# A 512-column second product with the residual one block later, small passes on GpSimd, and a reordered opening

### What is the reference?

```python
emb = silu(t) @ ada_w + ada_b;      shift, scale, gate_msa = split(emb, 3)
norm = where(m, layernorm(x) * (1 + scale) + shift, 0)
fwd = gelu(norm @ ssm_w1 + ssm_b1) @ ssm_w2 + ssm_b2        # exact gelu
bwd = the same with bwd_w1, bwd_b1, bwd_w2, bwd_b2           # flips cancel
x = x + gate_msa * where(m, fwd + bwd, 0)
ff_ada = silu(t) @ ffada_w + ffada_b;  shift_mlp, scale_mlp, gate_mlp = split(ff_ada, 3)
ff_norm = layernorm(x) * (1 + scale_mlp) + shift_mlp
return x + gate_mlp * (gelu_tanh(ff_norm @ ff_w1 + ff_b1) @ ff_w2 + ff_b2)
```

### Which lines change?

From block 2 to block 13 the second product multiplies the high part of the hidden chunk with the high and the low second weights side by side in one 512-column matmul, and with the low part of the hidden chunk in one of 256 columns. A tile then has two sums, in two banks of `ps_o` and in the third and fourth chunk's banks of `ps_h`; ScalarE copies one of them out and VectorE adds them. The gate and the gated bias are two passes over the whole block on GpSimd, there are two `gated` buffers, and the residual comes one step later. Blocks 0, 1, 14 and 15 keep the form of before. Negated mean and variance plus epsilon move from VectorE to GpSimd. In the opening the loads are in another order, the second embedding's two rows are made before block 0's first product, and some copies move between VectorE and ScalarE.

```diff
-        gated = sb("gated", [P, BW])
+        gated = [sb(f"gated{q}", [P, BW]) for q in range(2)]
+        side = [sb(f"side{j}", [P, D]) for j in range(2)]
-        w2_hi = [sb(f"w2_hi{f}", [P, HC, D], F32R) for f in range(2)]
-        w2_lo = [sb(f"w2_lo{f}", [P, HC, D], F32R) for f in range(2)]
+        w2s = [sb(f"w2_split{f}", [P, HC, 2, D], F32R) for f in range(2)]
+        w2_hi = [w2s[f][:, :, 0, :] for f in range(2)]
+        w2_lo = [w2s[f][:, :, 1, :] for f in range(2)]
+        wide_psum = (ps_o[:, 0:2, :], ps_o[:, 2:4, :],
+                     ps_h[:, 2, :].rearrange("p (m d) -> p m d", d=D), ps_h[:, 3, :].rearrange("p (m d) -> p m d", d=D))
...
# SyncE: loads of the opening
             load_ada(0, 0, 1, ada_w, s_ada0)
-            for h in range(2):
-                load_weights(w1[0], ssm_bwd_w1, h, s_w1l[0])
+            load_ada(1, 0, 1, ffada_w, s_ada[1])
+            load_weights(w1[0], ssm_bwd_w1, 0, s_w1l[0])
...
-            load_ada(1, 0, 2, ffada_w, s_ada[1])
-            for h in range(2):
-                load_weights(w2[0], ssm_bwd_w2, h, s_w2l[0])
             load_x(1, 1)
+            load_ada(1, 1, 2, ffada_w, s_ada1)
+            load_weights(w1[0], ssm_bwd_w1, 1, s_w1l[0])
             load_ada(0, 2, 3, ada_w, s_adag[0])
             load_ada(1, 2, 3, ffada_w, s_adag[1])
             load_x(2, 0)
+            for h in range(2):
+                load_weights(w2[0], ssm_bwd_w2, h, s_w2l[0])
...
# GpSimd
             def reciprocal_std(b, q):
+                pool.wait_ge(s_aggr, b + 1)
+                nc.gpsimd.tensor_tensor(vare[q][:], mv[q][:, :, 1], eps4[:], ALU.add).then_inc(s_var, 1)
+                nc.gpsimd.tensor_tensor(negm[q][:], mv[q][:, :, 0], minus4[:], ALU.mult).then_inc(s_negm, 1)
                 pool.wait_ge(s_var, b + 1)
...
+            def times_gate(b, q, f):
+
+                upd = gated[q][:].rearrange("p (t d) -> p t d", d=D)
+                pool.wait_ge(s_gated, NT * b + NT)
+                nc.gpsimd.tensor_tensor(upd, upd, gate[f].unsqueeze(1).broadcast_to([P, NT, D]),
+                                        ALU.mult).then_inc(s_mult, 1)
+
+            def add_gated_bias(b, q, f):
+                upd = gated[q][:].rearrange("p (t d) -> p t d", d=D)
+                pool.wait_ge(s_mult, b - (WIDE0 - 1))
+                nc.gpsimd.tensor_tensor(upd, upd, gateb[f][:].unsqueeze(1).broadcast_to([P, NT, D]),
+                                        ALU.add).then_inc(s_upd, 2)
...
# ScalarE: the copy, at the end of each step
+            def low_part(b, t):
+
+                act.wait_ge(s_o, NT * b + (t + 1))
+                nc.scalar.activation(side[t % 2][:], wide_psum[t][:, 1, :], ACT.Copy).then_inc(s_side, 1)
...
+                if not last:
+                    for t in range(NT):
+                        if t >= 2:
+                            act.wait_ge(s_gated, NT * (i - 1) + (t - 1))
+                        low_part(i - 1, t)
...
# VectorE
+            def join(b, q, t):
+                if t == 0:
+                    dve.wait_ge(s_res, b - 1)
+                dve.wait_ge(s_side, NT * (b - WIDE0) + (t + 1))
+                nc.vector.tensor_tensor(gated[q][:, t * D:(t + 1) * D], wide_psum[t][:, 0, :],
+                                        side[t % 2][:], ALU.add).then_inc(s_gated, 1)
...
-                g_low(i, q, 0)
-                g_low(i, q, 1)
-                residual(i - 2, fprev[0])
-                g_low(i, q, 2)
-                g_low(i, q, 3)
-                if not last:
-                    n_low(i + 1, 1 - q)
-                gate_half(i - 1, fprev[1], 0)
+                for c in range(HC):
+                    g_low(i, q, c)
+                n_low(i + 1, 1 - q)
+                residual(i - 3, 1 - q, fres)
                 if not tail:
                     scale_rows(i + 2, fnext)
-                gate_half(i - 1, fprev[1], 1)
+                else:
+                    residual(i - 2, q, fres)
+                for t in range(NT):
+                    join(i - 1, 1 - q, t)
...
# TensorE
+                if after_wide and c >= 2:
+                    pe.wait_ge(s_gated, NT * (i - 2) + (c + 1))
...
+            def wide_product(b, q, f):
+
+                pe.wait_ge(s_ghi, HC * b + HC)
+                pe.wait_ge(s_gated, NT * b)
+                for t in range(NT):
+                    if t >= 2:
+                        pe.wait_ge(s_glo, HC * (b + 1) + (t + 1))
+                    for c in range(HC):
+                        nc.tensor.matmul(wide_psum[t], g_hi[q][:, c, t * P:(t + 1) * P], w2s[f][:, c, :, :],
+                                         start=(c == 0), stop=False)
+                pe.wait_ge(s_glo, HC * b + HC)
+                for t in range(NT):
+                    for c in range(HC):
+                        ins = nc.tensor.matmul(wide_psum[t][:, 0, :], g_lo[q][:, c, t * P:(t + 1) * P],
+                                               w2_hi[f][:, c, :], start=False, stop=(c == HC - 1))
                     ins.then_inc(s_o, 1)
...
             bias_row(1, 0)
+            embed(embed_rows(1)[0], 1, 0, s_ada[1], biased=True)
             pe.wait_ge(s_id, 1)
-            keep_warm(WARM[1])
             transposes(0, early=True, first=True, tiles=range(HEAD))
+            bias_row(1, 1)
             transposes(0, early=True, first=True, tiles=range(HEAD, NT))
-            embed(embed_rows(1)[0], 1, 0, s_ada[1], biased=True)
+            embed(embed_rows(1)[1], 1, 1, s_ada1, biased=True).then_inc(s_emb, 1)
...
-            bias_row(1, 1)
-            embed(embed_rows(1)[1], 1, 1, s_ada[1], biased=True).then_inc(s_emb, 1)
             transposes(1, early=True)
```

More of the change, by code:

```diff
@@ L37 @@
 EPS = 1e-6
+WIDE0 = 2
 HEAD = 2
@@ L41 @@
 CONDB = 8
-WARM = (6, 3)
+WARM = 7
 ONES = 32
@@ L101, in build @@
         mhalf = sb("mhalf", [P, NT])
+        eps4 = sb("eps4", [P, NT])
+        minus4 = sb("minus4", [P, NT])
         rstd = [sb(f"rstd{q}", [P, NT]) for q in range(2)]
@@ L112, in build @@
         s_ada0 = sem("ada_shift_loaded")
+        s_ada1 = sem("ffada_scale_loaded")
         s_adag = [sem(f"ada_gate_loaded{f}") for f in range(2)]
@@ L141, in build @@
         s_var = sem("variance_ready")
+        s_negm = sem("negated_mean_ready")
         s_stat = sem("stats_ready")
@@ L164, in build @@
         s_gated = sem("gated_ready")
+        s_side = sem("low_part_of_tile_copied")
+        s_mult = sem("update_times_gate_ready")
         s_upd = sem("update_ready")
@@ L251, in _ @@
             nc.gpsimd.memset(mhalf[:], -0.5).then_inc(s_const, 1)
+            nc.gpsimd.memset(eps4[:], EPS).then_inc(s_const, 1)
+            nc.gpsimd.memset(minus4[:], -1.0).then_inc(s_const, 1)
             nc.gpsimd.memset(ident[:], 0.0).then_inc(s_id0, 1)
@@ L261, in neg_mean_rstd, with add_bias @@
             def neg_mean_rstd(b, q):
+                pool.wait_ge(s_negm, b + 1)
                 pool.wait_ge(s_rstd, b + 1)
                 nc.gpsimd.tensor_tensor(nmr[q][:], negm[q][:], rstd[q][:], ALU.mult).then_inc(s_nmr, 1)
-            def add_bias(b, f, j):
-                half = gated[:, 2 * j * D:(2 * j + 2) * D].rearrange("p (t d) -> p t d", d=D)
-                pool.wait_ge(s_gated, 2 * b + (j + 1))
+            def add_bias(b, q, f, j):
+                half = gated[q][:, 2 * j * D:(2 * j + 2) * D].rearrange("p (t d) -> p t d", d=D)
+                pool.wait_ge(s_gated, NT * b + (2 * j + 2))
                 nc.gpsimd.tensor_tensor(half, half, gateb[f][:].unsqueeze(1).broadcast_to([P, 2, D]),
                                         ALU.add).then_inc(s_upd, 1)
+            def times_gate(b, q, f):
[8 more added lines that the diff above has]
+                                        ALU.add).then_inc(s_upd, 2)
             def add_shift(b, f):
@@ L298, in _ @@
                                     ALU.mult).then_inc(s_silu, 1)
-            pool.wait_ge(s_const, 1)
+            pool.wait_ge(s_const, 3)
             reciprocal_std(0, 0)
@@ L302, in _, with step @@
             split_lo(w1_lo[0], w1[0], w1_hi[0], 0, s_whi, 1)
-            split_lo(w1_lo[0], w1[0], w1_hi[0], 1, s_whi2, 1)
-            split_lo(w2_lo[0], w2[0], w2_hi[0], 0, s_whi, 2)
+            split_lo(w1_lo[0], w1[0], w1_hi[0], 1, s_whi, 2)
             reciprocal_std(1, 1)
             add_shift_tail(1)
-            split_lo(w2_lo[0], w2[0], w2_hi[0], 1, s_whi, 3)
-            def step(i, q, fprev, fnext, tail=False, split=None):
-                add_bias(i - 2, fprev[0], 1)
+            split_lo(w2_lo[0], w2[0], w2_hi[0], 0, s_whi, 3)
+            split_lo(w2_lo[0], w2[0], w2_hi[0], 1, s_whi, 4)
+            def step(i, q, fprev, fnext, plain=False, tail=False, split=None):
+                if plain:
+                    add_bias(i - 2, q, fprev, 1)
+                else:
+                    times_gate(i - 2, q, fprev)
+                if not tail:
+                    reciprocal_std(i + 2, q)
+                    neg_mean_rstd(i + 2, q)
+                if not plain:
```

(167 more changed lines are left out.)

1 line of the change is left out of this document (removed).

### What did one profiled run look like?

How to read it: one execution, slowest core, us unless ns; L and a number is a source line. 1 busy time by engine, 2 the same in 40 slices (tenths; PEclk the granted TensorE clock), 3 DMA queues, 4 the chain that set the end, 5 groups by cost and what they waited for, 6 DMA issues and landing times.

```text
span 211.3 us, 3690 instructions
## 1 busy us (share of the span) xinstructions
PE 205.9 (97%) x1321; PEld 184.7 (87%) x1321; DVE 176.1 (83%) x370; ACT 133.9 (63%) x233; POOL 124.4 (59%) x96
## 2 busy tenths in 40 slices
PE   7899999999999999999999999999999999999993
PEld 3578898998989899898989899898989989898993
DVE  7799999899799897899999897979889796462645
ACT  4369687929578494968779292956839294735400
POOL 3466385658391925949593946839294774617140
PEclk9999999999999999999999999999999999999999
DMA  6998830000000000000000000020202002020205
GB/s 203 343 405 286 275 121 0 5 0 0 0 3 0 3 0 0 0 0 0 3 0 0 0 5 0 0 102 2 99 0 99 0 16 83 0 99 0 99 3 199
DMA packets 5201, 12.96 MB, mean 61 GB/s; under 512 B 706, under 2 KB 1090, under 8 KB 5188
## 3 DMA queue, kind: packets, MB, share of 16 engines
q1 hardware_dynamic: 5042, 12.72, 16.4%
q10 hardware_dynamic: 146, 0.07, 0.2%
HBM read 8.60 MB, written 4.19 MB: 61 GB/s over the span
## 4 chain that ended last, share of the span: by engine, by line
PE 94%; DMA 2%; DVE 1%; SPq 1%; issue 0%; DVEq 0%
PE ps_o L792 43%; PE ps_h L774 42%; PE ps_n L757 7%; DMA adaw<-ada_w 2%; PE ps_o L737 2%; PE ps_n L792 1%; PE ps_h L737 1%; DVE norm L582 0%; SPq L209 0%; DVE norm L637 0%; DVE norm L633 0%; DVE gated L718 0%; PE ps_o L731 0%; DVE X L724 0%; SPq L199 0%
## 5 line engine op out<-in xcount | busy, mean ns | idle before, releaser
L269 POOL TENSOR_TENSOR gated<-gated,gateb 128x512 f32<-128x512 f32 x30 | 49.1, 1637 | 60.5 <-DVE gated L550 60.4
L439 ACT ACTIVATE ps_h<-ps_h,cond 128x512 f32<-128x512 f32 x64 | 42.3, 661 | 53.1 <-PE ps_h L774 50.3
L792 PE MATMUL ps_o<-w_hi,g_hi 128*128 128x256 f32 x252 | 72.4, 287 | 0.0
L792 PE MATMUL ps_o<-w_hi,g_lo 128*128 128x256 f32 x252 | 71.3, 283 | 0.0
L792 PE MATMUL ps_o<-w_lo,g_hi 128*128 128x256 f32 x252 | 71.3, 283 | 0.0
L774 PE MATMUL ps_h<-n_hi,w_hi 128*128 128x512 f32 x128 | 50.2, 392 | 0.0
L774 PE MATMUL ps_h<-n_hi,w_lo 128*128 128x512 f32 x128 | 50.0, 391 | 0.0
L792 PEld LDWEIGHTS ps_o<-w_lo,g_hi 128*128 128x128 f32 x252 | 48.4, 192 | 0.1
L792 PEld LDWEIGHTS ps_o<-w_hi,g_hi 128*128 128x128 f32 x252 | 48.3, 192 | 0.1
L792 PEld LDWEIGHTS ps_o<-w_hi,g_lo 128*128 128x128 f32 x252 | 48.3, 192 | 0.0
L543 DVE TENSOR_TENSOR g_lo<-ps_h,g_hi 128x512 fp32r<-128x512 f32 x64 | 42.2, 682 | 7.0 <-ACT g_hi L442 6.7
(11 more groups left out here) (72 smaller groups left out, 196.6 us busy)
## 6 DMA issues: line engine op xcount, KB each, us to landing
X<-x SPq DMA_DIRECT2D x7, 512.0 KB, 5.6
y<-X SPq DMA_DIRECT2D x7, 512.0 KB, 2.6
w<-ssm_bwd_w SPq DMA_DIRECT2D x4, 256.0 KB, 5.6
w<-ff_w SPq DMA_DIRECT2D x4, 256.0 KB, 6.3
adaw<-ada_w SPq DMA_DIRECT2D x3, 256.0 KB, 4.9
X<-x SPq DMA_DIRECT2D x2, 256.0 KB, 3.1
adaw<-ffada_w SPq DMA_DIRECT2D x1, 512.0 KB, 5.7
b2s<-b SPq DMA_DIRECT2D x1, 384.0 KB, 8.0
```

The costliest lines, as they stand in the source:

```text
L269: nc.gpsimd.tensor_tensor(half, half, gateb[f][:].unsqueeze(1).broadcast_to([P, 2, D]), ALU.add).then_inc(s_upd, 1)
L439: nc.scalar.activation(ps_h[:, c, :], ps_h[:, c, :], func, bias=b1s[:, f * HC + c:f * HC + c + 1]).then_inc(s_gelu, 1)
L792: ins = nc.tensor.matmul(dst, g[:, c, t * P:(t + 1) * P], w[:, c, :], start=(c == 0 and n == 0), stop=(c == HC - 1 and n == 2))
```

### How fast was the old version?

| what | value |
|---|---|
| time, median of three | 213.0 us |
| the profiled execution: time, span | 213.13 us, 211.3 us |
| TensorE (PE) busy | 205.9 us, 97% |
| VectorE (DVE) busy | 176.1 us, 83% |
| ScalarE (ACT) busy | 133.9 us, 63% |
| GpSimd (POOL) busy | 124.4 us, 59% |
| chain that ended last | PE 94%, DMA 2%, DVE 1% |
| low part of a hidden chunk (g_lo), VectorE, mean | 682 ns, 64 times |
| low part of a normalised half block (n_lo), VectorE, mean | 680 ns, 32 times |
| gating of one tile from PSUM, VectorE | 417 ns |
| shift of a whole block, GpSimd, mean | 2406 ns, 13 times |
| granted TensorE clock, whole span | 0.998 of full |

### Did it help?

Run time stayed within half a per cent, down by 0.31%.

The changed kernel takes 212.61 us (median, 212.20 to 213.22) against 213.19 us for the kernel before in the same runs; the ratio of the runs is 0.9969, with a 95% interval of 0.9954 to 0.9983. It is faster by some 0.6 us, where 2.8 us were forecast (213.0 to 210.2).

A forecast was written before the change was run, and what follows sets the result against it. TensorE was taken to bound the kernel. Wide second products −2.9 us, the opening −0.8 and the join loop +0.8 summed to about 210.1 us; the forecast said 210.2 us, range 208.6 to 212.6.

The forecast's parts named there:

- TensorE bounds the kernel without a hole between the blocks: Where the change acts, TensorE has no hole between two blocks and is 94% of the span's chain of waits.
- The wide form saves 0.24 us in each of twelve blocks: Second product: 32 of 48 matmuls become 16 of 512 columns, 5.59 us in all; about 2.9 us less over twelve blocks.
- The opening saves 0.8 us: Bias row and second embedding leave the space between block 0's first product and block 1's transposes; 0.8 us counted.
- The loop of the joins: Next first product's third chunk waits for the third join: 8.6 us against TensorE's 9.1; 0.8 us charged for eight masked steps.
- The strongest way to the other side: Join loop some 0.6 us longer than TensorE's in eight masked steps, 512-column matmuls saving little: about 214 us; slower 0.14.
- the rivals: Explanations of the loss tested later: ScalarE's splits delay the joins, the turn to the second half, wide matmuls save nothing; no chances given.

### Why the prediction failed

The prediction was 210.2 us, made of 2.9 us less on TensorE's second products, 0.8 us less in the opening and 0.8 us more for a new loop in which TensorE waits for VectorE's joins (the adds of a tile's two sums). The kernel took 212.61 us, 0.6 us less than before: the wide product gave 2.3 us, the opening some 0.6, and some 2.5 were lost again (from the timelines, good to a few tenths). The main cause of that loss, and of the missed forecast: in two steps GpSimd splits the second half's weights beside VectorE's masked residual (four passes, one to a tile, that add the gated update to x), the residual grows from 1.66 to 3.94 and 4.68 us, the joins come late, and TensorE, which may not overwrite the third chunk's bank before the third join, loses 2.5 us. With the same splits moved to before the first residual the kernel took 210.2 us on a chip where the changed kernel took 213.01 us.

Step by step:

- TensorE bounds the kernel without a hole between the blocks: right for the kernel before. After the change it has two, of 0.40 and 1.26 us of waiting.
- The wide form saves 0.24 us in each of twelve blocks, 2.9 us: right in kind, the size was off. A step fell from 12.10 to 11.91 us, and twelve such steps give 2.3 us. The sixteen wide matmuls of a block averaged 0.234 us and not 0.228, as the first eight, right behind the transposes, took 1.93 us and only the second eight 1.81.
- The opening saves 0.8 us: the space between block 0's and block 1's first products fell by 0.84 us (9.52 to 8.68), but block 0's began 0.27 us later in the profile after (12.15 in place of 11.88), and 0.59 us was left at block 3. In the profiles of the runs that place varied from 11.64 to 12.45 us, so the size is known to a few tenths only.
- The loop of the joins costs 0.8 us over the eight masked steps: this is the step that failed. It named the right chain, residual, scaling, joins, third chunk, but took the residual at its mean of 0.59 us a pass in every step. That mean is of no pass: half of them took 0.476 us or less, and the longest 1.52. The loop, counted from the end of a first product to the third join, was put at 8.6 us; undisturbed it took 7.3 (62.59 to 69.93 us in the profile after), and 0.7 us of the difference is the residual, 1.66 us and not 2.36. So an undisturbed step has slack: the third join ended at 69.93 us and the third chunk began at 71.79, so 1.9 us and not a few tenths. The two disturbed steps exceeded it: the residual was longer by 2.28 and 3.02 us, less 1.9 that leaves 0.4 and 1.1, and TensorE waited 0.40 and 1.26. The term was 0.8 us for eight steps and measured 2.5 in two: 2.2 in the two first products, and 0.3 in the second product of the second one's step, where the late joins also pushed back ScalarE's table load for the other gelu.
- The strongest way to the other side was said to be that loop, slowed by GpSimd, in eight steps and to 214 us. The mechanism was the right one; it struck in two steps, and came to 212.6.
- That the kernel with the splits moved took just the 210.2 us of the forecast is luck: there the loop cost nothing, not 0.8 us, and the wide form gave 2.3 us, not 2.9.

How the rivals fell: with ScalarE's splits alone moved away the kernel took 212.6 us, with first products of 5.87 and 7.08 us in the two stalled blocks (6.16 and 7.01 with the change as it is); with GpSimd's pairs of splits moved two steps earlier as well it took 212.6 us and the stalls moved two blocks earlier, 6.07 and 7.13 us, while the old places took 5.47. So neither ScalarE's splits nor the turn to the second half is the main cause. That wide matmuls save nothing is ruled out by the undisturbed steps, 11.91 us for 12.10. With one split a step in four steps it took 211.7 us: the bias pass, late by then, fell on the residual as well (residuals of 2.6 to 3.7 us), which shows a second part of the mechanism: a late join delays GpSimd's own passes into the next residual.

### What carries over to other kernels?

A change that puts a wait of the bounding engine behind another engine's in-order queue makes every slow stretch of that queue count, also those that were hidden before: look for the slowest instance of each pass on the new loop, not for its mean, and for what ran beside it. Work that is done once (here the splitting of weights, 5.8 us on GpSimd) belongs where the engine that it disturbs has nothing of that kind to do; moved there it took 5.1 us and the kernel 2.8 us less, where the change as it is gave 0.6. If the joins come late once, GpSimd's later passes slide onto the next residual: with the splits spread over four steps the residuals grew by 6.4 us in all, with two steps by 5.3, and half of TensorE's loss stayed.

### What did the runs show of the hardware?

A VectorE pass with two operands in SBUF (residual, 128x256 float32) took 0.47 us alone and up to 1.51 us while GpSimd worked on SBUF operands; GpSimd's two splits took 2.56 us with no such pass beside them and 2.91 beside the residual. One by one, the passes of the longer residual (from 102.47 us) took 1.42, 1.51, 1.51 and 0.47 us; beside the middle two ran GpSimd's splits, of 1.47 and 1.46 us. So beside a run of splits each of these VectorE passes took about as long as one split. It can be GpSimd that is held up: in the kernel before GpSimd's bias pass took 2.29 us when VectorE's scaling had begun 0.1 us earlier, and 1.29 us alone. VectorE's passes that read PSUM kept their time beside GpSimd's 2.40 us passes (0.69 us, at 71.96 us), and so did the statistics with one SBUF operand (1.39 us, at 70.18).

The Trainium skill, "SBUF — State Buffer", section "Who interferes with whom", says that a VectorE instruction with two SBUF inputs contends with a GpSimd instruction that reads SBUF, that issue order decides which of them waits, and that one with at most one SBUF input outside the two-port modes does not contend. The trace agrees: 0.47 us against 1.51, 1.29 against 2.29 where VectorE had begun first, and the unchanged 0.69 and 1.39.
